# Attention: the products with the values of two key blocks in one step, every second step

**Profile.** The page is one execution under the profiler, slowest core; times in us unless marked ns, Lnnn a source line. Parts: engine busy times, 40 slices in busy tenths (PEclk is TensorE's granted clock), DMA queues, the critical chain, the costliest instruction groups (busy, mean ns, idle before and its releaser), DMA issues. The chain is left out here.

```text
span 2537.2 us, 49339 instructions
## 1 busy us (share of the span) xinstructions
PE 2077.3 (82%) x16104; PEld 1449.9 (57%) x16104; DVE 1543.8 (61%) x4196; ACT 1417.7 (56%) x2765; POOL 1139.0 (45%) x1594
## 2 busy tenths in 40 slices
PE   5758999405999999999999999999999787789960
PEld 4546777303666566666655666666666465567640
DVE  7756556533566666666666666666666377555651
ACT  3646666303666666666666666666666365566640
POOL 0775006773443444344444434443443057600576
PEclk9878999855999999999999999989899798899995
DMA  5466889516877787787778878877787012588872
GB/s 127 136 191 200 247 238 266 148 43 175 233 216 222 213 237 213 217 234 226 218 218 232 225 218 228 231 220 211 217 233 221 18 38 93 181 249 240 260 216 78
DMA packets 382770, 496.56 MB, mean 196 GB/s; under 512 B 43956, under 2 KB 316212, under 8 KB 382516
## 3 DMA queue, kind: packets, MB, share of 16 engines
q1 hardware_dynamic: 326644, 308.21, 45.7%
q0 software_dynamic: 53248, 184.07, 22.4%
q10 hardware_dynamic: 2624, 1.13, 0.3%
HBM read 252.56 MB, written 214.95 MB: 184 GB/s over the span
## 5 line engine op out<-in xcount | busy, mean ns | idle before, releaser
L1358 DVE CUSTOM_DVE_ANT_0 at_junk<-at_ps_s,at_rel 128x512 bf16<-128x512 f32 x1024 | 664.8, 687 | 283.6 <-PE at_ps_s L959 231.1
L1132 ACT ACTIVATE at_probs<-at_ps_t 128x512 f32<-128x512 f32 x1024 | 559.6, 597 | 116.2 <-PE at_ps_t L944 101.9
L1141 ACT COPY at_src<-at_ps_r 128x512 f32<-128x512 f32 x512 | 301.5, 589 | 420.1 <-PE at_ps_r L971 379.2
L944 PE MATMUL at_ps_t<-tab_ident,at_rel 128*128 128x128 f32 x3328 | 504.4, 293 | 0.0
L517 POOL DMA_INDIRECT ffn_zg<-rows_z,rows_home x256 | 253.6, 991 | 377.4 <-issue 375.2
L944 PEld LDWEIGHTS at_ps_t<-tab_ident,at_rel 128*128 128x128 f32 x3328 | 378.0, 147 | 72.4 <-issue 9.4
L959 PE MATMUL at_ps_s<-at_ks,at_qs 24*128 24x512 f32 x1024 | 317.6, 520 | 34.4 <-DVE at_mx L1358 28.4
L507 POOL DMA_INDIRECT rows_x<-ffn_xe,rows_index x256 | 260.4, 1017 | 188.3 <-ACT ffn_xe L459 109.1
L985 PE MATMUL at_ps_v<-at_probs,at_v 128*32 128x256 f32 x4096 | 340.5, 405 | 0.2 <-ACT at_probs L1132 0.2
L718 DVE TENSOR_TENSOR ffn_h<-ffn_silu,ffn_ps_gate 128x512 f32<-128x512 f32 x248 | 170.2, 686 | 262.6 <-ACT ffn_silu L480 261.9
L1206 POOL COPY at_far<-at_src 128x4 f32<-128x4 f32 x256 | 48.3, 189 | 614.1 <-ACT at_src L1141 614.1
(11 more groups left out here) (196 smaller groups left out, 3305.6 us busy)
## 6 DMA issues: line engine op xcount, KB each, us to landing
at_band<-at_src POOLq DMA_DIRECT2D x256, 574.0 KB, 4.9
at_rel<-at_band SPq DMA_DIRECT2D x512, 143.5 KB, 3.8
ffn_w_expert<-rows_w SPq DMA_DIRECT2D x92, 768.0 KB, 5.1
ffn_xg<-rows_x SPq DMA_DIRECT2D x92, 256.0 KB, 4.0
rows_z<-ffn_y SPq DMA_DIRECT2D x92, 256.0 KB, 5.5
rows_x<-ffn_zero SPq DMA_DIRECT2D x46, 256.0 KB
at_rel<-at_band SPq DMA_DIRECT2D x64, 128.0 KB, 3.4
at_rel<-at_band SPq DMA_DIRECT2D x64, 127.5 KB, 3.3
```

The lines of the kernel that those rows point to most:

```text
L944: ins = pe.matmul(ps_t[:, i, HALF * n + P * l:HALF * n + P * (l + 1)], rel[:, c % RREL, l, 2 * hp + i, kb * P:(kb + 1) * P], ident[:], sta ...
L1132: act.activation(probs[:, kp, 2 * hp + i].rearrange("p n q -> p (n q)"), ps_t[:, i, :], ACT.Exp).then_inc(exp_done.sem, 1)
L1141: act.copy(src[:, l, 2 * hp:2 * hp + 2, 0:BAND], ps_r[:, :, 0:BAND]).then_inc(qr_out.sem, 1)
L1358: dve.tensor_tensor_reduce(out=junk[:, i, :], in0=ps_s[:, i, :], in1=rel[:, c % RREL, l, h, :], scale=1.0, scalar=-3e38, op0=ALU.add, op1= ...
```

**Starting point.**

| | before |
|---|---|
| median of 3 runs | 2537.84 us (2534.02 to 2538.44) |
| profiled execution | 2538.99 us, its span 2537.2 us |
| TensorE busy | 2077.3 us, 82% |
| VectorE busy | 1543.8 us, 61% |
| ScalarE busy | 1417.7 us, 56% |
| GpSimd busy | 1139.0 us, 45% |
| granted TensorE clock, mean | 0.9 |
| products with the values (line 985), TensorE | 340.5 us in 4096 instructions |

**Computes.**

```python
x = x + 0.5 * ffn(layernorm(x))
x = x + attn(layernorm(x))          # 16 heads of 8 features
x = x + 0.5 * ffn(layernorm(x))

# attn
scores = einsum('bhqd,bhkd->bhqk', q, k) + einsum('bhqd,qkd->bhqk', q, rel_pos)
attn = softmax(scores / sqrt(8))
local_ctx = einsum('bhqk,bhkd->bhqd', attn, v)
global_attn = elu1(q) @ M / (elu1(q) @ z + 1e-6)
out = (gate * local_ctx + (1 - gate) * global_attn) @ Wo.T + bo
```

**Change tried.**

`values` of two key blocks are issued one behind the other at the end of steps 0 and 2; steps 1 and 3 have none. Nothing is added or left out; waits and operands of each product stay as they are.

```diff
@@ slot(c) of TensorE
                     if leaving(c) is not None:
                         leave(c, k)
-                    if k < 2 and item(c - 1) is not None:
-                        values(c - 1, 2 + k)
-                    elif k >= 2 and item(c) is not None:
-                        values(c, k - 2)
+                    if k == 0 and item(c - 1) is not None:
+                        values(c - 1, 2)
+                        values(c - 1, 3)
+                    elif k == 2 and item(c) is not None:
+                        values(c, 0)
+                        values(c, 1)
```

**Predicted.** The prediction took TensorE to bound the attention, with its sum of work unchanged. From 2538 us it took off 40 us for the pairs and added 58 us for waits, giving about 2555 us, range 2516 to 2596.

**After the run.** Change in run time: +1.7%.

The kernel takes 2576.68 us (median of 8 runs, 2575.12 to 2587.59) against 2536.54 us of the kernel before (8 runs, 2527.53 to 2539.78): the ratio is 1.0167, with 95% interval 1.0149 to 1.0184. The change makes it 40 us slower.

What follows compares the result with a forecast made beforehand.

Steps and rivals of the forecast that it cites:

- What bounds the attention: In the attention TensorE sets the pace, busy 188.11 of 200 us; its work stays, the change only makes its steps unequal.
- The gain of a pair: At the end of steps 0 and 2, the second of two neighbouring `values` saves 0.15 us; 256 pairs, about 40 us.
- The harm in steps: Waits for banks after unequal steps: 0.45 us in 60% of 192 pairs, 52 us, and 0.1 us in 64 others, 6 us.
- the forecast 18: Net rise over the whole kernel: 58 us of harm in the steps against 40 us of gain from the pairs.
- the 0.1 us foreseen: After a step without `values`, the next scores wait about 0.1 us for the bank read by VectorE's second maximum.
- the other products in the odd steps: About half of the odd steps hold a projection or turn that fills the hole; the harm was counted in 60% of 192 pairs.
- the sum itself, 2538 - 40 + 58: Whole kernel: 2538 us, less 40 us saved by pairs, plus 58 us of waits, about 2555 us; slower had chance 0.60.

**Why the prediction was right in its direction and wrong in its size.**

Forecast were 2555 us, 17 us more than before; measured were 2576.68 us, 40 us more. The main cause is that a step without values ends before VectorE's second maximum and ScalarE's second exponential have freed their PSUM banks, so that TensorE stands in the step behind it. In a slot without other work for TensorE these waits are 0.32 and 0.36 us in each pair of steps. Net of what the pairs save, the steps cost about 20 us, and about 20 us more come from more time at the low clock, most of it behind TensorE's wait for the next sequence's queries. With the copies of the queries sent earlier, the columns of the two instructions halved and the second bank begun later, so that all these waits were gone, the changed order took 2594.73 us against 2612.93 us of the old order with the same alterations, 18 us less and not 40 us more. The four runs of each overlap, but span times granted clock does not: 2401 to 2406 us in the old order, 2374 to 2377 us in the changed one. With the halving and the early copies alone, which left the wait for ScalarE, the changed order was still 37 us slower.

- **What bounds the attention.** The forecast took TensorE, with the unequal steps as the only harm. That held: every gain and loss is in TensorE's own sequence, while the idle time ahead of VectorE's maxima rose from 283.6 to 400.6 us and cost nothing by itself.
- **The gain of a pair, estimated at 0.15 us, 40 us in all.** Right. Two products behind one another take 1.00 us and not twice 0.57 us; the products with the values fell by 2.48 us in a sequence, 40 us in 16.
- **The harm in steps, estimated at 58 us.** Right in sum, in part by luck: at full clock scores, transposed scores and the waits of the turns rose by 3.72 us in a sequence, 60 us in 16, which leaves 20 us net for the forecast 18. The parts were off. VectorE's bank costs 0.32 us in a bare pair for the 0.1 us foreseen, because the forecast took a step without values to last 1.75 us and it lasts 1.59: the step of 2.32 us from which it was reckoned held 0.17 us of waiting for ScalarE's bank (0.48 us of weight loads for the transposed scores, 0.31 us where nothing is waited for). Such waits of the old order, 0.11 and 0.17 us in a bare pair, were not deducted from the harm either. And a step that holds another product does not hide all: the transposed scores behind it take 0.57 us for 0.33. About 0.5 us of the 3.72 is no wait for a bank but the longer wait for the queries, which the forecast did not have.
- **Where.** The forecast had the other products in the odd steps fill the hole. That held: with the pairs only in slots 0 to 3, where most odd steps hold such a product, the kernel took 2544.13 us, 9 us more than before, of it 1 us outside the clock; only in slots 4 to 7, 2574.64 us, 39 us more, of it 21 us outside the clock.
- **The step that failed is the sum itself, 2538 - 40 + 58, which has no term for the clock.** It takes every duration from rows at full clock. In sequences 1 to 13 TensorE ran at 1.2 GHz for 9.19 us in a sequence before and 13.13 us after. Half of the difference in 16 sequences is 32 us by these two traces. Over all runs, span times the share of the clock held back is 258 us before (19 runs) and 278 us after (10 runs), 20 us more, and what is left of the span grew from 2276 to 2297 us, 21 us for the forecast 18.
- **What the clock follows.** Many low stretches begin in or just behind TensorE's long waits. The one for the next sequence's queries in slot 4 lasted 43.0 us in 16 sequences before and 51.7 us after; the projection that starts the copies sits in step 3 of slot 0, behind the new pair of step 2. Of the 3.94 us in a sequence by which the low clock grew, 3.15 us lie in slot 4. With the copies sent half a slot earlier in both orders the wait was gone after the first sequence, the kernels took 2505.0 and 2540.76 us, and the change raised the time lost to the clock by 7 us (240.3 to 247.5) in place of 20. So this wait brings most of the additional low clock, and the forecast had neither the wait nor the clock. But it is not the main cause of the whole: 36 us still lay between the two kernels, 28 of them outside the clock. What brings the other low stretches that were added was not tested.

**What to carry to other kernels.**

Where an engine works ahead of two others through two banks each, what counts is not only its sum of work but what lies between the end of a bank's filling and the next use of that bank: a job that looks like plain work there may be what hides the other engines' latency, and bunching it saves little and opens a hole. The Trainium skill, "Perfetto Trace Analysis", section "Matmuls", asks for independent matmul groups to rotate through different banks so that the evacuation of one overlaps the next group; this trace agrees, and it shows a limit: with two banks TensorE waited where its work between two uses was shorter than the evacuation (1.59 us in the step, against 1.85 us until VectorE's second bank was free). Such waits stand in no bracket when they fall within a group: compare the length of groups with the same count. And look for the clock behind each added wait of TensorE: here it was half of the cost.

**What the runs showed of the hardware.**

- A product with the values costs 0.57 us from its start to the next scores when it stands alone, and a second one behind it 0.43 us. The 0.41 us in which the weight load stands idle stood once behind such a pair (16 loads) as behind one product (8 loads). The Trainium skill, "TensorEngine Tiling (Array Packing)", section "Key Properties", says that a change of tiling mode drains the engine; the products with the values use 32 columns and the scores 24 rows, and the 0.14 us saved agree with one drain less, though no run shows the drain by itself.
- Putting the position term of one bank between the transposed scores of the two banks, in the kernel with early copies and halved columns, made a plain step of the old order 2.72 us long in place of 2.15 us and the kernel 196 us slower (2612.93 against 2416.84 us), without a product more and with no engine waited for in such a step. A 0.17 us idle stretch of the weight load stands ahead of the second bank's scores; whether the rest is further draining or the lost overlap of the two row groups stays open.
- Halving the columns of VectorE's maximum (512 to 256) cut it from 0.62 to 0.35 us from start to start. One exponential of ScalarE fell from 0.60 to 0.38 us, but two behind one another only from 1.09 to 0.82 us in the bare steps, as the second starts when TensorE has filled its bank.
- In that slowest kernel of all TensorE was busy for the whole of a stretch of 1200 us of the profiled execution, and the clock in it was full (1.00), where it was 0.95 over the same stretch of the kernel before. It was not so in each run: the mean clock of the whole span was 0.927 in this one and 0.913 to 0.928 in the others. Busy time by engine in the stretch (us, then TensorE, its weight load, VectorE, ScalarE, GpSimd, granted clock, DMA share, GB/s):

```profile
700.00:1900.00 1200.00, 1200.00 (x10407) 758.16 (x10400) 508.96 (x2266) 601.51 (x1347) 511.35 (x893) 1.00 0.76 214
```
